# Joining the two halves of a search on TensorE, key loads three ahead, and the queries' sums two batches ahead

**Profiler page.** How to read it: one execution, slowest core, us unless ns; L and a number is a source line. 1 busy time by engine, 2 the same in 40 slices (tenths; PEclk the granted TensorE clock), 3 DMA queues, 4 the chain that set the end, 5 groups by cost and what they waited for, 6 DMA issues and landing times. The chain is left out here.

```text
span 1854.7 us, 28389 instructions
## 1 busy us (share of the span) xinstructions
PE 1600.9 (86%) x7445; PEld 951.3 (51%) x7446; DVE 908.9 (49%) x2230; ACT 691.2 (37%) x1443; POOL 551.5 (30%) x621
## 2 busy tenths in 40 slices
PE   6998676777776465999999999749999999999998
PEld 4665562355554221334434434336666666666665
DVE  3555699430000677888888888332322223222232
ACT  1221223314333241776666667402222222222222
POOL 0001112427777112112232222333223232332322
PEclk8999877889998685999999999869999999999999
DMA  4001846327775576345555554401212112121121
GB/s 142 23 34 34 307 154 213 102 65 166 164 158 107 175 204 130 76 119 128 131 146 125 146 120 110 143 27 31 32 30 35 30 33 32 30 35 30 33 32 27
DMA packets 156624, 178.86 MB, mean 96 GB/s; under 512 B 30097, under 2 KB 134321, under 8 KB 155281
## 3 DMA queue, kind: packets, MB, share of 16 engines
q1 hardware_dynamic: 129794, 144.24, 28.0%
q0 software_dynamic: 25920, 33.60, 10.9%
q10 hardware_dynamic: 848, 0.27, 0.1%
HBM read 114.23 MB, written 62.20 MB: 95 GB/s over the span
## 5 line engine op out<-in xcount | busy, mean ns | idle before, releaser
L2387 PE MATMUL d_ps<-W,d_xT 128*128 x1136 | 369.5, 469 | 1.2 <-ACT d_xT L2439 1.2
L2052 DVE TENSOR_REDUCE t_nm<-t_ps 128x1 f32<-128x512 f32 x512 | 315.8, 681 | 17.4 <-PE t_ps L1803 16.7
L1977 ACT ACTIVATE t_pr<-t_ps 128x512 f32<-128x512 f32 x512 | 267.9, 603 | 105.2 <-PE t_ps L1852 103.8
L2478 DVE SCALAR_TENSOR_TENSOR d_a<-d_th,d_ps 128x352 f32<-128x352 f32 x142 | 74.0, 521 | 437.3 <-ACT d_th L2448 333.3
L2387 PEld LDWEIGHTS d_ps<-W,d_xT 128*128 128x128 f32 x1136 | 206.0, 191 | 116.5 <-issue 27.2
L1803 PE MATMUL t_ps<-W 96*128 96x512 bf16 x512 | 201.7, 399 | 20.9 <-DMA W<-qk 20.1
L2426 PE MATMUL d_ps<-W,d_bT 128*128 (+1 forms) x852 | 209.6, 388 | 0.7 <-DVE d_bT L2494 0.7
L1852 PE MATMUL t_ps<-W 108*128 108x512 bf16 x512 | 194.2, 383 | 6.6 <-DVE f_att L2064 3.9
L2341 POOL DMA_INDIRECT d_xg<-rows,d_idx x71 | 70.1, 987 | 377.4 <-DMA d_idx<-slots 310.7
L2426 PEld LDWEIGHTS d_ps<-W,d_bT 128*128 128x128 f32 (+1 forms) x852 | 150.3, 189 | 39.4 <-issue 24.5
L1863 PE MATMUL t_ps<-t_pr,t_va 128*17 128x512 f32 x1024 | 134.7, 598 | 0.0
(11 more groups left out here) (245 smaller groups left out, 2320.2 us busy)
## 6 DMA issues: line engine op xcount, KB each, us to landing
e_w<-in_w SPq DMA_DIRECT2D x128, 128.0 KB, 2.7
W<-qk SPq DMA_DIRECT2D x64, 192.0 KB, 3.6
acc<-b_zero SPq DMA_DIRECT2D x8, 1024.0 KB, 14.4
p_acc<-acc SPq DMA_DIRECT2D x16, 512.0 KB, 6.4
W<-qk SPq DMA_DIRECT2D x64, 128.0 KB, 4.0
qk<-k_cut SPq DMA_DIRECT2D x16, 384.0 KB, 4.3
qk<-p_part SPq DMA_DIRECT2D x16, 384.0 KB, 4.4
W<-in_W1T SPq DMA_DIRECT2D x8, 704.0 KB, 4.8
```

Of the source, the lines that this page charges most:

```text
L1977: act.activation(pr[:, x % NPR, :], ps[:, p_bank(s, j), :], ACT.Exp, scale=float(HD) ** -0.5)\
L2052: dve.tensor_reduce(nm[u][:, x:x + 1], ps[:, turn(x), :], AX.X, ALU.max, negate=True)\
L2387: last = pe.matmul(ps[:, HB + 2 * half + w, 0:HH], xT[u][:, d, :], m.W[:, bass.ds(off + ((w * DT + d) * H2 + half * HH), HH)], start=(d == ...
L2478: dve.scalar_tensor_tensor(a[:, half, :], th[:, half, :], 1.0, ps[:, HB + 2 * half, 0:HH], ALU.add, ALU.mult)\
```

**Timings so far.**

| | us |
|---|---|
| median of three runs | 1852.57 (1851.63 to 1858.47) |
| the profiled execution's own time | 1856.47 |
| span of its trace | 1854.7 |
| TensorE busy in the span | 1600.9 (86%) |
| VectorE busy | 908.9 (49%) |
| ScalarE busy | 691.2 (37%) |
| GpSimd busy | 551.5 (30%) |
| `project_1` on VectorE, one batch: two sums, statistics | 1.22 + 1.23, 1.41 + 0.38 + 0.17 |
| remainder, normalisation, last part | 1.23, 1.38, 1.23 |

**Computes.**

```python
x = x + jnp.tanh(g_xattn[0]) * _L0_xattn_ref(_layernorm(x), ctx, ctx, Wq, Wk, Wv, 1)
x = x + jnp.tanh(g_ffn[0]) * _L0_ffn_ref(_layernorm(x), router_weight, expert_bias, w1, w2, sw1, sw2)
x = x + jnp.tanh(g_xattn[1]) * _L1_xattn_ref(_layernorm(x), ctx, ctx, Wq, bq, Wk, bk, Wv, bv, Wo)
x = x + jnp.tanh(g_ffn[1]) * _L1_ffn_ref(_layernorm(x), Wg, W1, W2, W3)
...
# _L0_ffn_ref: 64 experts, 6 for each token, CAP = 96 tokens for each expert and batch of 512
xs = jnp.zeros((E * CAP + 1, h), x.dtype).at[slot].set(x[token_of])
hmid = jax.nn.gelu(jnp.einsum('ech,ehf->ecf', xs, w1), approximate=True)
y = jnp.einsum('ecf,efh->ech', hmid, w2).reshape(E * CAP, h)
out = jnp.zeros((t, h), x.dtype).at[token_of].add(y_pair)
shared = jax.nn.gelu(x @ sw1.T, approximate=True) @ sw2.T
...
# _L1_xattn_ref
q = (xq @ Wq.T + bq).reshape(B, N, HEADS, HEAD_DIM).transpose(0, 2, 1, 3)
k = (xk @ Wk.T + bk).reshape(B, M, HEADS, HEAD_DIM).transpose(0, 2, 1, 3)
```

**Patch.** In `moe_0` the halves of the search are joined by two matmuls with slices of the identity, which put both into PSUM side by side on partitions 0 to 63; VectorE copies them from there. These matmuls (`"m"` in `ORDER`) stand behind the third `hidden` group and ahead of `("s", 1)`. Three buffers take the keys' input, with three loads issued at the start; each later load is issued ahead of the store of the batch before, and the experts' first weights and the fill of the slots' table are issued between them. In `project_1` loops over two batches become straight code, accumulators and parts have three buffers, sums are computed two batches ahead of the projection, in two places of VectorE's order, and the queries' stores are issued three batches behind the sums' stores.

```diff
@@ -755,8 +755,9 @@
     AHEAD = 4
 
     EARLY_H, EARLY_S = 4, 3
+    NC = 3
     ORDER = (("k", 0), ("k", 1), ("h", 0), ("k", 2), ("k", 3), ("h", 1), ("k", 4), ("k", 5), ("s", 0), ("k", 6), ("k", 7),
-             ("h", 2), ("k", 8), ("s", 1), ("h", 3))
+             ("h", 2), ("k", 8), ("m", 0), ("s", 1), ("h", 3))
     PIECES = [(n, piece) for n in range(EARLY_S, B) for piece in range(0 if n >= EARLY_H else FT, 2 * CT)]
     with ExitStack() as ctx:
         def sb(name, shape, dt=F32):
@@ -782,7 +783,7 @@
         xgT = [sb(f"e_xgT{u}", [P, DT, CAP]) for u in range(2)]
         ge = [sb(f"e_g{u}", [P, CAP]) for u in range(2)]
         y = [sb(f"e_y{u}", [CAP, D]) for u in range(NB)]
-        cT = [sb(f"k_cT{u}", [P, DT, S]) for u in range(2)]
+        cT = [sb(f"k_cT{u}", [P, DT, S]) for u in range(NC)]
         wk = sb("k_wk", [P, DT, D])
         kb = sb("k_kb", [P, DT])
         full = sb("k_full", [P, DT, S])
@@ -816,7 +817,7 @@
         added = [dma_counter(nc, m, f"e_added{u}") for u in range(NB)]
         wk_in = sem("k_w_in")
         kb_in = sem("k_b_in")
-        ctx_in = [sem(f"k_ctx_in{u}") for u in range(2)]
+        ctx_in = [sem(f"k_ctx_in{u}") for u in range(NC)]
         spared = sem("v_spared")
         spare_out = sem("v_spare_out")
         k_done = sem("k_done")
@@ -837,8 +838,8 @@
         @block.sync
         def _(sp):
             def load_ctx(n):
-                sp.dma_start(cT[n % 2][:, :, :], m.ins["ctxT"].rearrange("(t p) n -> p t n", p=P)[:, :, n * S:(n + 1) * S])\
-                  .then_inc(ctx_in[n % 2], 16)
+                sp.dma_start(cT[n % NC][:, :, :], m.ins["ctxT"].rearrange("(t p) n -> p t n", p=P)[:, :, n * S:(n + 1) * S])\
+                  .then_inc(ctx_in[n % NC], 16)
 
             def store_keys(n):
                 for c in range(PARTS):
@@ -849,8 +850,8 @@
                                  cut[n % 2][e * P // 2:(e + 1) * P // 2, :, :, :].rearrange("r t c s -> r (t c) s")).then_inc(k_stored[n % 2], 16)
 
             sp.dma_start(wk[:, :, :], m.ins["WkT1"].rearrange("(t p) n -> p t n", p=P)).then_inc(wk_in, 16)
-            load_ctx(0)
-            load_ctx(1)
+            for n in range(NC):
+                load_ctx(n)
             sp.dma_start(sw1[:, :, :], m.ins["sw1T"].rearrange("(t p) n -> p t n", p=P)).then_inc(sw_in, 16)
             sp.dma_start(sw2[:, :, :], m.ins["sw2T"].rearrange("(t p) n -> p t n", p=P)).then_inc(sw_in, 16)
 
@@ -861,14 +862,15 @@
                 sp.dma_start(w1[u][:, :, :], m.ins["w1"][e].rearrange("(t p) f -> p t f", p=P)).then_inc(w_in[u], 16)
                 sp.dma_start(w2[u][:, :], m.ins["w2"][e]).then_inc(w_in[u], 16)
 
-            for e in range(NB):
-                weights(e)
-            for n in range(B):
-                if n + 2 < B:
+            for n in range(B + 1):
+                if n + NC < B:
                     sp.wait_ge(k_done, DT * (n + 1))
-                    load_ctx(n + 2)
-                store_keys(n)
-                if n == 0:
+                    load_ctx(n + NC)
+                if n:
+                    store_keys(n - 1)
+                if n < NB:
+                    weights(n)
+                if n == B // 2:
 
                     sp.wait_ge(spared, 1)
                     for c in range(SLOTS // P // P):
@@ -876,9 +878,6 @@
                                      spare[:, :, :].rearrange("p s a -> p (s a)")).then_inc(spare_out, 16)
                     sp.dma_start(m.slots1[SLOTS:SLOTS + P, :].rearrange("(b s) a -> b (s a)", b=1), spare[0:1, :, :].rearrange("p s a -> p (s a)"))\
                       .then_inc(spare_out, 16)
-            sp.wait_ge(kept, ROUNDS)
-            sp.dma_start(both[:, 0:CAP], cand[0:E0, :]).then_inc(moved, 16)
-            sp.dma_start(both[:, CAP:2 * CAP], cand[E0:2 * E0, :]).then_inc(moved, 16)
             for e in range(NB, E0):
                 weights(e)
             sp.wait_ge(spare_out, 16 * (SLOTS // P // P + 1))
@@ -983,10 +982,10 @@
                 at_least(pe, full_done, DT * (n - 1))
                 if n == 0:
                     pe.wait_ge(wk_in, 16)
-                pe.wait_ge(ctx_in[n % 2], 16 * (n // 2 + 1))
+                pe.wait_ge(ctx_in[n % NC], 16 * (n // NC + 1))
                 for e in range(DT):
                     for d in range(DT):
-                        last = pe.matmul(ps[:, KB + n % 2 * DT + e, :], wk[:, d, e * P:(e + 1) * P], cT[n % 2][:, d, :],
+                        last = pe.matmul(ps[:, KB + n % 2 * DT + e, :], wk[:, d, e * P:(e + 1) * P], cT[n % NC][:, d, :],
                                          start=(d == 0), stop=(d == DT - 1))
                     last.then_inc(k_done, 1)
 
@@ -998,11 +997,19 @@
                         pe.wait_ge(sw_in, 32)
                     for f in range(FT):
                         hidden(n, f)
+                elif what == "m":
+
+                    pe.wait_ge(full_done, DT * (B - 1))
+                    pe.wait_ge(kept, ROUNDS)
+                    for half in range(2):
+                        last = pe.matmul(ps[0:E0, XB, half * CAP:(half + 1) * CAP], m.ident[:, half * E0:(half + 1) * E0], cand[:, :],
+                                         start=True, stop=True)
+                    last.then_inc(moved, 1)
                 elif what == "s":
                     for t in range(CT):
                         second(n, t)
             pe.wait_ge(full_done, DT * B)
-            pe.wait_ge(found, 4 * ROUNDS)
+            pe.wait_ge(found, 4 * ROUNDS + 1)
             pe.transpose(ps[0:CAP, XB, 0:E0], first[:, :], m.ident[0:E0, 0:E0]).then_inc(firstT, 1)
             for n in range(EARLY_S):
                 if ("s", n) not in ORDER:
@@ -1124,9 +1131,10 @@
                 dve.tensor_copy(cand[:, r * R8:(r + 1) * R8], eight[r % 2][:, :]).then_inc(kept, 1)
                 if r == 9:
                     add_shared(0)
-            dve.wait_ge(moved, 32)
+            dve.wait_ge(moved, 1)
+            dve.tensor_copy(both[:, :], ps[0:E0, XB, 0:2 * CAP]).then_inc(found, 1)
             for r in range(ROUNDS):
-                find(both[:, :], first[:, r * R8:(r + 1) * R8], 2 * ROUNDS + 2 * r)
+                find(both[:, :], first[:, r * R8:(r + 1) * R8], 2 * ROUNDS + 1 + 2 * r)
                 if r == 8:
                     add_shared(1)
             slots()
...
-        acc = [[sb(f"p_acc{a}{u}", [P, CT, D]) for u in range(2)] for a in range(2)]
+        acc = [[sb(f"p_acc{a}{u}", [P, CT, D]) for u in range(NBUF)] for a in range(2)]
...
-        part = [sb(f"p_part{u}", [P, DT, PARTS, S], BF16) for u in range(2)]
+        part = [sb(f"p_part{u}", [P, DT, PARTS, S], BF16) for u in range(NBUF)]
...
         def _(sp):
-            def load_acc(n, u):
+            def load_acc(n):
                 for a in range(2):
-                    sp.dma_start(acc[a][u][:, :, :], m.acc[a][0:T, :].rearrange("(c t p) d -> p c t d", p=P, t=CT)
-                                 [:, bass.ds(n, 1)].rearrange("p a t d -> p (a t) d")).then_inc(acc_in[u], 16)
-
-            def store_queries(n, u):
+                    sp.dma_start(acc[a][n % NBUF][:, :, :], m.acc[a][n * S:(n + 1) * S, :].rearrange("(t p) d -> p t d", p=P))\
+                      .then_inc(acc_in[n % NBUF], 16)
...
+            def store_sums(n):
+                sp.wait_ge(x_done, n + 1)
+                if n + NBUF < B:
+                    load_acc(n + NBUF)
+                sp.dma_start(m.sums[n * S:(n + 1) * S, :].rearrange("(t p) n -> p t n", p=P), m.x[:, n * CT:(n + 1) * CT, :])\
+                  .then_inc(x_stored, 16)
...
+            load_acc(0)
             sp.dma_start(wq[:, :, :], m.ins["WqT1"].rearrange("(t p) n -> p t n", p=P)).then_inc(w_in, 16)
-            load_acc(1, 1)
...
+            load_acc(1)
+            load_acc(2)
+            for n in range(B + 3):
+                if n < B:
+                    store_sums(n)
+                if n >= 3:
+                    store_queries(n - 3)
...
+                at_least(act, part_out[n % NBUF], 32 * (n // NBUF))
+                act.activation(part[n % NBUF][:, :, 0, :], full[n % 2][:, :, :], ACT.Copy).then_inc(part_done[0], 1)
...
+            def added(n, a):
+                xc = m.x[:, n * CT:(n + 1) * CT, :]
+                if a == 0:
+                    dve.wait_ge(acc_in[n % NBUF], 32 * (n // NBUF + 1))
+                    dve.tensor_tensor(xc, xc, acc[0][n % NBUF][:, :, :], ALU.add).then_inc(half_done, 1)
+                else:
+                    dve.wait_ge(half_done, n + 1)
+                    dve.tensor_tensor(xc, xc, acc[1][n % NBUF][:, :, :], ALU.add).then_inc(x_done, 1)
...
+            added(0, 0)
+            added(0, 1)
+            statistics(0)
+            added(1, 0)
             normalised(0)
-
...
-            def body(n, i, u, ahead):
-
-                behind = not (isinstance(n, int) and n == 0)
-                if ahead:
-                    statistics(n + 1, i + u, 1 - u)
-                if behind:
-                    remainder(n, 1 - u)
```

(152 more changed lines are left out.)

**Forecast.** The prediction took the second search's wait behind SyncE's key stores and VectorE's waits in the queries' stage as the bounds: 1852.6 - 12 - 7.5, about 1833 us, between 1822 and 1842.

**After the run.** New time over old: 0.9909, so faster.

| | before | after |
|---|---|---|
| median, us | 1858.0 (five runs, 1851.6 to 1859.2) | 1839.7 (five runs, 1835.3 to 1841.9) |
| ratio after / before, 95% interval | | 0.9909 (0.9883 to 0.9935) |
| span of the trace, us | 1854.7 | 1837.9 |

The kernel became about 17 us faster (0.0091 of 1855 us, the median of fifteen further runs of the kernel before), with 12 to 22 us inside the interval. The predicted time was 1833 us, with a range of 1822 to 1842.

What follows compares the result with a forecast made beforehand.

Steps and rivals of the forecast that it cites:

- The main cause: Experts' stage: SyncE, standing at key stores, delays the second search; joining on TensorE starts it 12 us earlier.
- Where the join lands: Experts' stage: join stands behind the third hidden group, held through ScalarE by key stores; second search near 371.5 instead of 383.48.
- 3 us from the loads ahead: Experts' stage: loading the keys' input earlier gains only about 3 us, from first rounds where loads were the wait.
- that ring of copies and stores: Experts' stage: ScalarE's key copies wait for stores through two `cut` buffers, 10.8 us apart; earlier loads don't shorten this.
- The experts start as much earlier: Experts' stage: experts start 12 us earlier too, as the hidden group behind the join takes as long as the search.
- The queries' stage: 7 to 8 us: Queries' stage: sums two batches ahead and third buffers fill VectorE's waits, some 1 us per batch over seven batches.
- the tail: Queries' stage: its end stays as it was; no gain was claimed there.
- The way to the other side: Experts' stage: TensorE held at join, ring several us longer; queries' stage stays chain-bound; about 1857 us (within 0.5%: 0.06).
- The sum: Whole kernel: 1852.6 less 12 for the experts' stage and 7.5 for the queries' stage, about 1833 us.

**Why the prediction came close, and where its steps missed.**

**The main cause.** The prediction said that the second search waited for SyncE, which stood at the key stores before it could issue the two joining transfers, and that a join on TensorE frees it. That is what made the kernel faster: with the join alone put on TensorE the kernel took 0.9934 of the time before (0.9912 to 0.9956), about 12 us (8 to 16) of the whole change's 17. In its trace the slots came 8.9 us earlier. SyncE's stand of 18 us at the stores stayed in that kernel and cost nothing.

**Where the join lands.** The prediction put it behind the third hidden group's second half, which waits for ScalarE, which waits for stores of the keys through two buffers. Right: a third buffer for the keys' parts brought the join 21 us earlier (353.0 instead of 374.1) and the kernel to 1820.6 us, 0.9807 of before (0.9779 to 0.9835).

**The failed step: 3 us from the loads ahead.** The prediction allowed about 3 us for the first rounds of that ring of copies and stores, since loads were the wait there. They gave none. With the new order of loads, stores and weights alone the time was 1.0001 of before (0.9989 to 1.0013). The traces show where it went. Counted from the stage's start, the copy of the fourth batch's keys came at 40.0 us on average in four executions with the new loads and at 41.9 in three with the old: nearly 2 us were won. Between it and the fifth copy lies a hidden group, and TensorE now waited in it (7.5 us in the trace after) for gelus that stand on ScalarE behind the fourth copy, which itself waited 6.5 us for a store. The fifth copy came at 52.7 against 52.9 us, the last at 85.0 to 87.0 against 84.9 to 86.0. So the ring ended when it had ended before.

**A cost that the prediction put at nothing: the clock.** With the loads ahead TensorE reached the third hidden group early and stood 15.8 us in its middle: the granted clock fell from full to 0.50 in the wait (1.2 GHz) and averaged 0.72 in the half group behind it, which took 5.11 us instead of 3.70. The Trainium skill, in "TensorE: Matmul & The Clock Gate", section "What's actually happening", says that the throttled clock is the default state and that activity releases it; the 0.50 in the wait and the 1.00 in the old kernel, where TensorE had stood 1.96 us before the half, agree.

The second search was to start 90.3 us behind the stage's start and started at 95.6. Of these 5.3 us, 3 are the loads' term and 1.4 the half group; the last copy was 1.0 us later in this trace (87.0 against 86.0), which is within what this copy scatters by. So the slots came 6.4 us earlier and not 12. Two more executions of the new code of this stage made the slots at 109.0 and 109.4 us instead of 110.9, and one more of the old at 115.8 instead of 117.4: 6.8 us on average.

**The experts start as much earlier.** Right within 0.3 us: the second search came 6.7 us earlier and the slots 6.4. But it was near its end. TensorE did the work left behind the join until 388.6 and waited 0.91 us for the search, where it had waited 10.3 us before. So an earlier join alone, with TensorE's other work in its place and held up by the ring as it is, had about 1 us left to give; that is read from this wait and wasn't tried.

**The queries' stage: 7 to 8 us.** Moving the sums and filling VectorE's waits shortened the stage as the prediction said, but the gain and its spread were off. Alone this stage's change gave 0.9966 of the time before (0.9947 to 0.9984), about 6 us. The stage took 103.6, 101.1 and 102.8 us in three executions of its old code and 97.1, 99.2 and 96.5 in three of the new, 4.9 us less on average. The prediction spread 1 us over seven batches. In these executions nothing was won up to the fourth batch's normalisation (38.4 us from the stage's start with the old code, 38.3 with the new, on average), 1.2 us on each of the last four (10.3 to 10.5 us a batch, then 8.8 to 9.5), and the tail from the last normalisation stayed (23.3 us before, 23.4 after). The place of the sums was the lever, more than the buffers: with the sums put back at their statistics and three buffers kept, a batch took 10.1 us in one execution. The buffers aren't spare, though: with two for the queries' parts the stage took 112.1 us in one execution, since its stores queue on SyncE behind the traffic of sums two batches ahead.

**The way to the other side**, in which TensorE holds its other work at the join and the longer ring costs several us (1857 us), did not come: the join never waited for the first search, which ended at about 354.5, almost 20 us before it, and the ring ended no later than before beyond its scatter.

**The sum.** The prediction took 19.5 us off 1852.6. Measured were about 17, or 18.3 between the medians of five runs. Of the 16.8 us between the two traces, 3.9 lie in stretches whose code is the same, so the two stages gave 12.9 in this pair: the total is nearer to the forecast than the terms are, and that is luck. The time of 1839.7 lies 6.7 us above the forecast; 2 to 3 of them are a low base, since the kernel before had medians of 1855.6 and 1854.9 in eight and in fifteen further runs.

What stays open: why the loop over the 64 experts took between 201.8 and 208.1 us in eight executions of the same code. It wasn't looked into.

**What to carry to other kernels.**

A small transfer costs what stands in front of it in its queue. The two joining transfers landed within 3.1 us of issue, and the search waited 21.7 us, because SyncE was at waits for other data. The Trainium skill, in "DMA: Bandwidth & Descriptors", section "Anatomy of one DMA — SWDGE (gpsimd) path", says that a wait for a semaphore happens on the issuing sequencer and not in the DMA engines; the profile's SyncE rows, with six issues over 18 us, agree for this queue.

Before loading inputs earlier, ask what the consumer waits for next. If the wait only changes its name, from load to store, the outputs' ring is the limit: here one more output buffer was worth 19 us, and one more input buffer, with its new order of loads, nothing. And work moved ahead moves its transfers ahead too; see whose stores then stand behind them.

Follow such a ring operation by operation, as a buffer may be only one way to break it. Here the last part of a batch stands on GpSimd behind the remainder of the next batch, and that remainder needs the next copy. Doing the second and the last part of a batch ahead of the next copy and remainder would cut that tie with two buffers kept; that is read from the order of the work and wasn't tried.

**What was unexpected of the hardware.**

Starting a group of matmuls early and stopping in its middle made its second half slower than in a group started late: 5.11 us at a granted clock of 0.72 after a stand of 15.8 us, against 3.70 us at 1.00. With the join alone, where TensorE had stood 1.97 us before it, the same half took 3.70 us at 1.00. The stand need not be long: with three buffers for the keys' parts it was 3.3 us, behind a stretch of 12 us in which TensorE was busy at 1.00, and the half took 5.27 us at 0.69.

Stretches of unchanged code scatter from one execution to the next by as much as some terms of the sum: the experts' loop by 6 us (201.8 to 208.1), what follows the queries' stage by some 4.5 us (1144.2 to 1148.8), and the kernel before by 9.5 us over fifteen runs (1851.4 to 1860.9).
